# The last batch's attention tokens: normalised and stored in the second phase of a two-phase decoder layer

## What was changed

`x_tok` and `stats` move out of the first phase's memory into memory that both phases share, and so does the semaphore `x1_stored`, which the second phase neither clears nor primes again. `x3` becomes another name for `x_tok`. For the last batch the first phase now ends with the statistics: `variance`, `deviation`, `normalise` and `store_x1` of batch 3 are left out of it, and so is SyncE's wait on `x1_stored`. The second phase does them in `prepare(0)`, with three new small tiles (`last_part`, `last_mean`, `last_rstd`) and four new semaphores. Apart from that, `expert_shift` moves ahead of `add_residual(15)`.

```diff
-        x_tok = sb("x_tok", [P, TT, D])
-        stats = sb("stats", [P, TT, 6])
+        x_tok, stats = shared.x_tok, shared.stats
...
-        x1_stored = sem("x1_stored")
+        x1_stored = shared.x1_stored
+        primed.append(x1_stored)
...
-                if ends_batch(g) and batch_of(g):
+                if ends_batch(g) and batch_of(g) and has_next(g):
                     store_x1(batch_of(g))
-                    if has_next(g):
-                        load_x(batch_of(g) + 1)
+                    load_x(batch_of(g) + 1)
...
-            sp.wait_ge(x1_stored, PRIMED + 16 * (B - 1))
             sp.wait_ge(firsts_loaded, PRIMED + 32)
...
-                if ends_batch(g):
+                if ends_batch(g) and more:
                     deviation(batch_of(g))
...
                 if g == 15:
                     expert_variance()
+                    expert_shift()
                 add_residual(g)
-                if g == 15:
-                    expert_shift()
-                if ends_batch(g):
+                if ends_batch(g) and has_next(g):
                     variance(batch_of(g))
                 if has_next(g):
                     mask_state(g + 1, 0)
-                if ends_batch(g):
+                if ends_batch(g) and has_next(g):
                     normalise(batch_of(g))
...
-        return range(primed[0].num, primed[-1].num + 1)
+        return [semaphore.num for semaphore in primed if semaphore is not x1_stored]
...
-        x3 = sb("x3", [P, TT, D])
+        x3 = shared.x_tok
...
                 load_expert_tokens(0)
                 load_up(0)
+                sp.wait_ge(last_normed, PRIMED + TT)
+                sp.dma_start(x1_dram[bass.ts(B - 2, T), :].rearrange("(t p) d -> p t d", p=P), x3[:, :, :])\
+                    .then_inc(x1_stored, 16)
                 sp.wait_ge(we_loaded, PRIMED + 16)
                 for f in range(1, SLOTS):
                     load_up(f)
+                sp.wait_ge(x1_stored, PRIMED + 16 * (B - 1))
...
                 x_hi(b, 0)
                 x_hi(b, 1)
+                sc.wait_ge(last_var_ready, PRIMED + 1)
+                sc.activation(last_rstd[:, 1, :], last_rstd[:, 0, :], ACT.Sqrt).then_inc(last_std_ready, 1)
                 sc.activation(a_hi[:, :, :], a_raw, ACT.Copy).then_inc(consts_ready, 1)
...
+            def last_tokens():
+                dve.wait_ge(last_std_ready, PRIMED + 1)
+                link = waiter(last_step, 2)
+                link(dve.reciprocal(last_rstd[:, 2, :], last_rstd[:, 1, :]))
+                for t in range(TT):
+                    dve.tensor_scalar(x3[:, t, :], x3[:, t, :], last_mean[:, t:t + 1], last_rstd[:, 2, t:t + 1],
+                                      ALU.subtract, ALU.mult).then_inc(last_normed, 1)
+
             def prepare(b):
+                moments(dve, shared.stats, last_part, last_mean[:, :], last_rstd[:, 0, :], waiter(last_step, 0))\
+                    .then_inc(last_var_ready, 1)
                 x_lo(b, 0)
                 x_lo(b, 1)
...
                 x_lo(b, 2)
                 x_lo(b, 3)
+                last_tokens()
                 channel_top(b, 0, 0)
```

More of the change, by code:

```diff
@@ L1326, in mixture @@
         e_rstd = sb("e_rstd", [P, 3, TT])
+        last_part = sb("last_part", [P, TT, 5])
+        last_mean = sb("last_mean", [P, TT])
+        last_rstd = sb("last_rstd", [P, 3, TT])
         h_ps = [pb("h1"), pb("h3")]
@@ L1399, in mixture @@
         x2_stored = sem("x2_stored")
+        x1_stored = shared.x1_stored
+        last_step = sem("last_step")
+        last_var_ready = sem("last_var_ready")
+        last_std_ready = sem("last_std_ready")
+        last_normed = sem("last_normed")
         def slot(b, item):
@@ L2458 @@
     tokens: object
+    x_tok: object
+    stats: object
+    x1_stored: object
     weights: object
@@ L2478, in decoder_layer @@
     with nc.sbuf_tensor("tokens", [P, TT, D], F32) as tokens, nc.sbuf_tensor("weights", [P, KT, D], F32) as weights, \
+            nc.sbuf_tensor("x_tok", [P, TT, D], F32) as x_tok, nc.sbuf_tensor("stats", [P, TT, 6], F32) as stats, \
+            nc.semaphore("x1_stored") as x1_stored, \
             nc.sbuf_tensor("ident", [P, P], F32) as ident, nc.sbuf_tensor("ident16", [P, P], BF16) as ident16:
-        shared = Shared(tokens, weights, ident, ident16)
+        shared = Shared(tokens, x_tok, stats, x1_stored, weights, ident, ident16)
         used = attention_and_experts(nc, shared, a["xT"], a["x"], a["wT"], a["bias_rows"], a["bias_parts"], a["bo"],
```

## The program it belongs to

```python
def _layernorm(x, axis=-1, eps=1e-05):
    m = jnp.mean(x, axis=axis, keepdims=True)
    v = jnp.var(x, axis=axis, keepdims=True)
    return (x - m) / jnp.sqrt(v + eps)
...
x = _layernorm(x + attention(x))                 # call it x1
x = _layernorm(x + expert(x, fside, ctx))        # x2: one expert's weights per batch, int8-style quantisation
x = _layernorm(x + ffn(x))                       # top 2 of 8 adapters per token
```

## Where the time went without the edit

| | us |
|---|---|
| median of three timed executions | 1132.45 |
| lowest, highest | 1130.33, 1132.54 |
| the profiled execution, in all | 1128.95 |
| its span, first to last instruction | 1127.1 |
| PE busy | 1030.8 (91%) |
| DVE busy | 717.8 (64%) |
| ACT busy | 402.7 (36%) |
| POOL busy | 295.3 (26%) |

### Its profile

One profiled execution on the slowest core, in us unless ns is written; L12 is line 12 of the kernel. 1 busy time (PEld: TensorE's weight loads), 2 busy tenths in 40 slices (PEclk: granted clock), 3 DMA queues, 4 the chain that ended last, 5 costly groups with the idle time before them and its releaser, 6 DMA issues.

```text
span 1127.1 us, 13755 instructions
## 1 busy us (share of the span) xinstructions
PE 1030.8 (91%) x4920; PEld 809.6 (72%) x4920; DVE 717.8 (64%) x1150; ACT 402.7 (36%) x623; POOL 295.3 (26%) x245
## 2 busy tenths in 40 slices
PE   3799999989999827999999899999999999999997
PEld 2577777767777625777768687777777877888885
DVE  4565786785576646957657867764976774554542
ACT  3234333323342233344443253434253434322231
POOL 2247674543224400201222200142110132200021
PEclk9899999999999968999999999999999999999999
DMA  7116664130021025243463152446143327134421
GB/s 261 62 61 232 214 232 146 61 104 10 10 92 31 1 78 225 99 161 111 163 219 123 39 210 103 170 158 233 39 158 134 133 79 276 57 140 154 172 66 56
DMA packets 47862, 142.98 MB, mean 127 GB/s; under 512 B 3497, under 2 KB 14633, under 8 KB 42161
## 3 DMA queue, kind: packets, MB, share of 16 engines
q1 hardware_dynamic: 28720, 118.71, 28.8%
q10 hardware_dynamic: 19072, 23.35, 6.4%
HBM read 114.66 MB, written 27.39 MB: 126 GB/s over the span
## 4 chain that ended last, share of the span: by engine, by line
PE 44%; DVE 13%; issue 3%; ACT 2%; POOL 1%; DMA 1%; DVEq 0%; ACTq 0%
PE f_h L106 7%; PE f_h L107 7%; PE f_h L108 7%; PE f_h L2172 4%; PE f_y L106 3%; PE f_y L107 3%; PE f_y L108 3%; DVE f_q_mem L1933 2%; DVE f_work L1913 1%; PE f_y L2362 1%; DVE f_work L1905 1%; PE f_z_sum L106 1%; PE f_z_sum L108 1%; PE f_z_sum L107 1%; PE f_z_second L107 1%
## 5 line engine op out<-in xcount | busy, mean ns | idle before, releaser
L106 PE MATMUL f_h<-f_xT_hi,f_up 128*128 128x512 f32 x352 | 140.5, 399 | 1.6 <-issue 0.9
L107 PE MATMUL f_h<-f_xT_hi,f_up 128*128 128x512 f32 x352 | 138.4, 393 | 0.0
L108 PE MATMUL f_h<-f_xT_lo,f_up 128*128 128x512 f32 x352 | 137.7, 391 | 0.0
L106 PE MATMUL ring<-w_hi,xT_hi 128*128 128x512 f32 x256 | 110.4, 431 | 24.4 <-POOL xT_lo L429 21.8
L1505 POOL TENSOR_TENSOR f_down_lo<-f_down_raw,f_down_hi 128x512 fp32r<-128x512 f32 x44 | 61.1, 1390 | 227.5 <-ACT f_down_hi L1555 227.5
L1710 ACT ACTIVATE f_work<-f_h 128x512 f32<-128x512 f32 x88 | 52.4, 596 | 171.4 <-PE f_h L2172 114.8
L1905 DVE TENSOR_TENSOR f_work<-f_work,f_weightT 128x512 f32<-128x512 f32 x88 | 65.1, 739 | 73.7 <-ACT f_work L1710 69.9
L1516 POOL TENSOR_TENSOR weights<-weights,f_rows 128x512 f32<-128x512 f32 (+1 forms) x24 | 31.9, 1360 | 299.9 <-ACT f_rows L1637 183.6
L1913 DVE TENSOR_TENSOR f_work<-f_h,f_work 128x512 f32<-128x512 f32 x88 | 60.8, 691 | 70.8 <-PE f_h L108 65.3
L107 PE MATMUL ring<-w_hi,xT_lo 128*128 128x512 f32 x256 | 103.7, 405 | 0.0
L108 PE MATMUL ring<-w_lo,xT_hi 128*128 128x512 f32 x256 | 103.5, 404 | 0.0
(11 more groups left out here) (306 smaller groups left out, 2244.0 us busy)
## 6 DMA issues: line engine op xcount, KB each, us to landing
f_up<-up_scratch SPq DMA_DIRECT2D x44, 1408.0 KB, 6.2
f_down_raw<-in_down_stream ACTq DMA_DIRECT2D x44, 256.0 KB, 3.6
f_x<-x_scratch SPq DMA_DIRECT2D x7, 1024.0 KB, 8.8
scaled_w<-in_up_stream SPq DMA_DIRECT2D x6, 704.0 KB, 5.4
up_scratch<-q_mem SPq DMA_DIRECT2D x6, 704.0 KB, 3.6
up_scratch<-scaled_w SPq DMA_DIRECT2D x6, 704.0 KB, 3.1
x_tok<-in_x SPq DMA_DIRECT2D x4, 1024.0 KB, 5.6
out<-f_x SPq DMA_DIRECT2D x8, 512.0 KB, 3.1
```

The lines of the kernel that those rows point to most:

```text
L106: pe.matmul(out, lhs_hi, rhs_hi, start=start, stop=False)
L107: pe.matmul(out, lhs_lo, rhs_hi, start=False, stop=False)
L108: return pe.matmul(out, lhs_hi, rhs_lo, start=False, stop=stop)
```

## On the chip

Change in run time: -0.73%.

| kernel | median, us | lowest to highest | ratio to before, 95% interval |
|---|---|---|---|
| before | 1132.37 | 1130.33 to 1132.54 (4 runs) | |
| after | 1123.76 | 1121.83 to 1124.18 (4 runs) | 0.9927 [0.9913, 0.9940] |

The change takes 8.6 us off; forecast were 8.4 us and 1124.0. The number came out. The traces show that it came out as a sum of three parts of which the prediction had one; that the other two nearly cancelled is luck. Timed again beside other runs, the same kernel takes 10.7 us off (1132.56 to 1121.87).

The account below looks back on a forecast made before the run. The bound was a chain over three engines and a DMA at the first phase's end, no engine's throughput. 8.81 - 0.15 - 0.15 - 0.1 = 8.4 us off the median 1132.45 gave 1124.0 us; range 1120.3 to 1127.0.

Parts of the forecast that it names:

- The pause: TensorE's idling between the phases: the first phase's end moves from 411.46 to 402.65, a gain of 8.81 us.
- One clear: In `prime`, ahead of the second phase: one semaphore more to clear and increment, between 0 and 0.3 us, taken as 0.15.
- the root: ScalarE's new root at the second phase's start, between second rounding and `a_hi`: on the path, 0 to 0.20, taken as 0.15.
- the tiles and moments: VectorE's six small instructions, reciprocal and four tiles at the second phase's start: hidden in waits, cost 0.
- The store beside the weights: Second phase's start: the 1 MB store runs beside the expert's weights' load, with 2.69 us of slack; cost taken as 0.1.
- The first of its three cases: Store and expert's weights take half of the turns each; the last 0.75 MB need 2.0 us more, hidden, cost 0.
- the slower rival: The store holds back the expert's weights and so the FFN; at 13 us of delay 1134.3 us; chance 0.03.
- The clock: TensorE's low-clock stretch falls differently over the logits: 1.3 us either way, 1125.3 or 1122.7; chance 0.08.
- the sum: Whole kernel: 8.81 less 0.15, 0.15 and 0.1 gives 8.4 us, taken from the median 1132.45.

Follow-up runs that it names:

- e8: The changed kernel with 40 more unused semaphores in the second phase, 8 clears and increments more on each engine: 1125.83 us, 0.9949 of before.
- e4: The changed kernel with two further 1 MB stores issued behind the last batch's store, into scratch rows written again later: 1123.32 us, 0.9915 of before.
- e2: The kernel before with only the expert's shift moved ahead of the last tile's sum: 1129.4 us, 0.9980 of before.
- after again: The changed kernel itself, unedited, timed once more in another group on another chip: 1121.87 us, 0.9904 of before.
- e11: The changed kernel with 32 bytes of unused memory in front of xT_raw in the first phase: 1126.82 us, 0.9957 of before.
- e12: The changed kernel with 32 bytes of unused memory in front of maskT in the second phase: 1120.04 us, 0.9894 of before.
- e7: The changed kernel with VectorE's f_scale instruction written as four instructions of one column: 1120.79 us, 0.9896 of before.
- e1: The changed kernel with the expert's shift put back behind the last tile's sum, the store staying in the second phase: 1124.57 us, 0.9929 of before.

## Review

### Why the prediction was right, and where it wasn't

- **The pause**, 8.81 - 0.15 less for the clear: right. 8.62 were measured; the chain of root, shift, tiles came as worked out (0.44 us from the root's end to the tiles, forecast 0.42). The sum, put "at 400.34, as before", came later: VectorE and not ScalarE ended the phase, by 0.18 us, since the sum waited 1.73 us for TensorE at the lower clock. Store and shift were each shown alone, 6.46 and 2.2.
- **One clear**: 0.27 by e8, not 0.15; **the root**: 0.10, not 0.15; **the tiles and moments**: 0, as said. A tenth at most each.
- **The store beside the weights**: 0, not 0.1. The first of its three cases, equal shares, is the right one; the slower rival fell with e4.
- **The clock**, a rival at 0.08: at the logits this is what happened, at 0.67 us of its 1.3. The prediction saw the risk and took no sign; in all eight traces with a pause between 5.5 and 6.4 us the low stretch was the long one, so it had one. The pause alone doesn't decide it: e2 had the long one, 12 us, after 14.30.
- **The step that failed is the sum**: "a time to be compared with the median is 1132.45 - 8.4" takes everything outside of the stage as unchanged. It isn't. In the traces of after and before the first phase is 1.37 us ahead and the second, from the first transpose, 4.9 us longer. Of the 1.37, 0.82 stand before the first tile, where no run tells a cause; the moved memory gives 0.1 us a tile, and the clock took some of that back. Of the 4.9, the clock at the start has 0.7 and at the last batch 1.3, two `f_scale` waits more than before 1.4; some 1.5 I can't name. That the medians came to 8.6 all the same is luck: the same kernel gave 10.7 in after again and, with 32 unused bytes (e11), 5.2 (1131.99 - 1126.82), which is about what the pause's 8.6 less the second phase's excess in e11's trace, 3.4, leave. That e11 lies 3 to 5 us above after where the traces show 1.4 in the first phase is not settled; its traced execution was the shortest of its five, 1123.88.

### What to carry to other kernels

Price a stage from its chain of waits, but don't call the rest unchanged: a change that moves memory can change the pace of matmuls that it doesn't touch, and behind one that starts a loop at another moment other instructions may meet there and the clock may fall elsewhere. Before believing that a gain belongs to the edit, run the kernel with an unused tile that moves memory again, and time it a second time. Forecast and result agreeing within 0.3 us proved nothing of the parts; these had to be read from two traces and from runs with one part each.

### What was unexpected of the hardware

- Where tiles lie in SBUF changes the interval of matmuls of 128x512 between 229 and 234 ns, 2%, by as little as 32 bytes (e11: 229.3 to 233.0), and in one case of matmuls whose own operands didn't move (e12: 229.1 to 230.5).
- A VectorE instruction of 128 x 4 waited 1.15 us for GpSimd (1.32 instead of 0.17); four of 128 x 1 in its place didn't wait (e7).
- After a shorter pause of TensorE the low clock lasted longer (12 us after 5.56, parts of 10 after 15.27, and of e1's first 10 after 8.75), but not always: 12 us in e2 after 14.30.
- One semaphore's clear with its increment at the phase's start: 0.27 us (e8).
